# First graph layer: the pick of node values per edge in steps of eight edge tiles in place of four

## The chip, the cores and the metric

The kernel runs on 1 core of one Trainium2 chip. The metric is device time in microseconds (us). Engines are named as the profile names them: PE is TensorE, DVE is VectorE, ACT is ScalarE, POOL is GpSimd, SP is SyncE, which here only issues DMAs.

## The reference, cut to what matters

Four graph layers follow one another, each behind a layer norm and a relu, on 3125 nodes of 256 numbers and 53125 edges sorted by target. The change lies in the first layer. Of it only this matters:

```
z  = feat @ W                      # 3125 x 2
el = z @ attn_l;  er = z @ attn_r  # one number per node
e  = leaky_relu(el[edge_src] + er[edge_dst], 0.2)
ex = exp(e - segment_max(e, edge_dst)[edge_dst])
out = segment_sum(ex / denom[edge_dst] * z[edge_src], edge_dst) + bias
```

So for each edge three numbers have to be fetched: the two of `z` at its source node and `er` at its target node. In the kernel this fetch is called the pick.

## The kernel before, in words

Nodes lie in 25 tiles of 128 (`NODE_TILES`), edges in 440 items of 128 (`ITEMS`; an edge tile that crosses into another node tile is there once for each). A stage is one `nc.Block()`: each engine has its own list of instructions there, ordered by program order and by semaphores alone, and the engines meet at the end of the block.

The pick is one such stage (L752 to L886). It fetches by multiplying with one-hot matrices. An edge's source node is split into its place in a node tile (0 to 127) and the number of that tile (0 to 24). Both places, of source and target, were stored in DRAM as bf16 rows (`src_rows_d`, `dst_rows_d`) by the first stage. A step takes `CHUNK` = 4 items, 512 edges:

- SP (`load`, L798 to L807) reads the step's 512 source places and its 512 target places, 1 KB each, and writes each to all 128 partitions, into one of four slots of `edge_rows` (`ROW_SLOTS`). Before the load of step t it waits until the places of step t-4 are made (L800).
- DVE (`places`, L851 to L857) compares both rows with the partition's number, which gives two 128 x 512 one-hot matrices in bf16, in one of two slots of `place_ring`. It waits for the row load and for PE's step t-2.
- PE (`pick`, L819 to L831) multiplies, per item, the source one-hot with the node values (three bf16 parts of 25 x 2 columns, added up in PSUM) and the target one-hot with three columns: 16 matmuls per step. It waits for places t, for DVE's multiply t-2 (the PSUM bank) and for ACT's copy t-2.
- POOL (`distance`, L780 to L790) and ACT (`mask`, L755 to L761) make a mask over the 25 node tiles, 1 where the tile is the edge's: POOL subtracts and squares, ACT takes relu(1 - square). There are `MASKS` = 8 slots of masks, and `mask` waits for the multiply eight steps before. ACT also copies the target's three columns out of PSUM (`keep_second`, L763 to L766).
- DVE multiplies PSUM with the mask (`pick`, L859 to L867) and sums over the 25 tiles (`add`, L869 to L872).

DVE's order within a step is written out in `three` (L874 to L877):

```
places(t, ...)
pick(t - 1, ...)
add(t - 2, ...)
```

`edge_rows`, `picked` and `er_parts` lie in the room of `acc`, which the layer doesn't use yet; `off_tile` and `tile_mask` lie in `g_ring`; `place_ring` has its own room, which later stages use too. `sums_rhs` is the right side of the sums of the stage after this one; the stage before this one keeps `mask_rows` and `edge_terms` in it and waits for their stores before it ends (L649).

Three other places are spoken of: the loads of x (L256), 1 KB rows, each to its own partition; the read-back of `tile_col` (L269), one row of 440 numbers in f32, 1760 B, written to all 128 partitions; and, in the fourth layer, DVE instructions on 520 columns (L2215, L2236).

Of the kernel before, what the change touches and what calls it, by code (L numbers as in the profile page):

```python
# [21 lines left out]
P = 128  # L22
# [53 lines left out]
def build(nc, io, out):  # L76
# [51 lines left out]
    with ctx:  # L128
# [502 lines left out]
        with nc.Block() as block:  # L631
# [112 lines left out]

        SPLIT = 512
        SPLITS = ATTR_COLS // SPLIT
        MASKS = EDGE_CHUNKS // SPLITS
        off_tile = flat(g_ring)[:, 0:400].rearrange("p (s k u n) -> p s k u n", s=2, k=2, u=CHUNK)
        tile_mask = flat(g_ring)[:, 400:400 + MASKS * CHUNK * NODE_TILES].rearrange("p (s u n) -> p s u n", s=MASKS, u=CHUNK)
        distances = sem("distances")  # L750

        with nc.Block() as block:  # L752
            @block.scalar
            def _(act):
                def mask(t, slot):  # L755

                    if not (isinstance(t, int) and t < MASKS):
                        act.wait_ge(picks_done, t - (MASKS - 1))
                    act.wait_ge(distances, t * 2 + 2)
                    act.activation(tile_mask[:, slot, :, :], off_tile[:, slot % 2, 1, :, :], ACT.Relu, scale=-1.0, bias=ones[:, 0:1]  # L760
                                   ).then_inc(masks_done, 1)  # L761

                def keep_second(t, slot):  # L763
                    act.wait_ge(vals_ready, t + 1)
                    act.copy(er_picked[:, bass.ds(t * CHUNK, CHUNK), :].rearrange("p u k -> p (u k)"),
                             bank[2 + slot][:, 0:CHUNK * 3]).then_inc(second_kept, 1)  # L766
# [7 lines left out]
                tile_loop(act, EDGE_CHUNKS - MASKS, MASKS, mask_and_keep, first=MASKS)  # L774
                for t in range(EDGE_CHUNKS - MASKS, EDGE_CHUNKS):
                    keep_second(t, t % 2)

            @block.gpsimd
            def _(pool):
                def distance(t, slot):  # L780

                    if not (isinstance(t, int) and t < 2):
                        hold(pool, "pool", masks_done, t - 1)
                    pool.tensor_tensor(off_tile[:, slot, 0, :, :],
                                       hi_col[:, bass.ds(t * CHUNK, CHUNK)].unsqueeze(2).broadcast_to([P, CHUNK, NODE_TILES]),
                                       iota_t[:].unsqueeze(1).broadcast_to([P, CHUNK, NODE_TILES]), ALU.subtract
                                       ).then_inc(distances, 1)
                    pool.wait_ge(distances, t * 2 + 1)
                    pool.tensor_tensor(off_tile[:, slot, 1, :, :], off_tile[:, slot, 0, :, :], off_tile[:, slot, 0, :, :], ALU.mult
                                       ).then_inc(distances, 1)  # L790

                distance(0, 0)
                distance(1, 1)
                tile_loop(pool, EDGE_CHUNKS - 2, MASKS, lambda t, u, rnd: distance(t, u % 2), first=2)

            @block.sync
            def _(sp):
                def load(t, slot, rnd):  # L798
                    if not (isinstance(t, int) and t < ROW_SLOTS):
# [7 lines left out]
                tile_loop(sp, EDGE_CHUNKS - ROW_SLOTS, ROW_SLOTS, load, first=ROW_SLOTS)  # L807

            @block.tensor
            def _(pe):  # L810
                pe.transpose(bank[6][0:NODE_TILES, 0:P], node_vals[:, 2, :], ident[:])
                for b in range(BLOCKS):
                    ins = pe.transpose(bank[4][0:NODE_TILES, b * IPB:(b + 1) * IPB], tile_onehot[:, b, :], ident[0:IPB, 0:IPB])
                ins.then_inc(er_turned_ready, 1)
                pe.wait_ge(er_rows_ready, 1)
                pe.matmul(er_items, er_turned, tiles_turned, start=True, stop=True).then_inc(er_items_ready, 1)
                pe.wait_ge(er_split, 1)

                def pick(t, slot, rnd):  # L819
                    pe.wait_ge(place_ready, t + 1)  # L820
                    if not (isinstance(t, int) and t < 2):
                        pe.wait_ge(picks_done, t - 1)
                        hold(pe, "pe", second_kept, t - 1)
                    for u in range(CHUNK):
                        e = slice(u * P, (u + 1) * P)
                        for part in range(3):
                            pe.matmul(bank[slot][:, u * VALS:(u + 1) * VALS], place_ring[:, slot, 0, e],  # L827
                                      node_parts[:, part, :], start=(part == 0), stop=(part == 2))
                        ins = pe.matmul(bank[2 + slot][:, u * 3:u * 3 + 3], place_ring[:, slot, 1, e],
                                        er_parts[:, bass.ds(t * CHUNK + u, 1), :].rearrange("p a k -> p (a k)"), start=True, stop=True)  # L830
                    ins.then_inc(vals_ready, 1)  # L831
                pick(0, 0, 0)
                pick(1, 1, 0)
                tile_loop(pe, EDGE_CHUNKS - 2, 2, pick, first=2)

            @block.vector
            def _(dve):
# [13 lines left out]
                def places(t, slot, row_slot, rnd):  # L851
                    dve.wait_ge(rows_in[row_slot], rnd * 32 + 32)
                    if not (isinstance(t, int) and t < 2):
                        dve.wait_ge(vals_ready, t - 1)
                    dve.tensor_scalar(place_ring[:, slot, :, :].rearrange("p k e -> p (k e)"),  # L855
                                      edge_rows[:, row_slot, :, :].rearrange("p k e -> p (k e)"),
                                      p_index[:], None, ALU.is_equal).then_inc(place_ready, 1)  # L857

                def pick(t, mask_slot):  # L859
                    slot = mask_slot % 2  # L860
                    dve.wait_ge(vals_ready, t + 1)
                    dve.wait_ge(masks_done, t + 1)
                    if not (isinstance(t, int) and t < 2):
                        dve.wait_ge(reduced, t - 1)
                    dve.tensor_tensor(picked[:, slot, :, :, :], bank[slot][:, 0:CHUNK * VALS].rearrange("p (u v n) -> p u v n", u=CHUNK, v=2),
                                      tile_mask[:, mask_slot, :, :].unsqueeze(2).broadcast_to([P, CHUNK, 2, NODE_TILES]), ALU.mult
                                      ).then_inc(picks_done, 1)  # L867

                def add(t, slot):  # L869
                    hold(dve, "dve", picks_done, t + 1)  # L870
                    dve.tensor_reduce(edge_vals[:, bass.ds(t * CHUNK, CHUNK), 0:2], picked[:, slot, :, :, :], X_AXIS, ALU.add
                                      ).then_inc(reduced, 1)  # L872

                def three(t, u, rnd):  # L874
# [5 lines left out]
                pick(0, 0)  # L880
                three(2, 2, 0)
                three(3, 3, 0)
                tile_loop(dve, EDGE_CHUNKS - 4, MASKS, three, first=4)
                pick(EDGE_CHUNKS - 1, (EDGE_CHUNKS - 1) % MASKS)
                for t in (EDGE_CHUNKS - 2, EDGE_CHUNKS - 1):
                    add(t, t % 2)  # L886


# [1680 lines left out]
```

## Time and profile before

| what | value |
|---|---|
| median of 3 runs | 1856.59 us (1855.64 to 1858.67) |
| profiled execution | 1859.16 us, span 1857.3 us |
| PE busy | 1420.1 us, 76% |
| DVE busy | 1381.2 us, 74% |
| POOL busy | 1020.3 us, 55% |
| ACT busy | 775.4 us, 42% |

The profile is that of one execution. Its times are counted from the start of the span; what lies around the span is 1.9 us. The busy shares are means over stages with different limits, so what follows is read from the pick's own stretch of the span.

### The profile page before, as it was taken

To read this page: it belongs to the slowest core of one execution; us is meant where nothing else is said; L and a number is where in the kernel's file an instruction comes from. 1 tells how busy PE (TensorE), PEld (TensorE's weight loads), DVE (VectorE), ACT (ScalarE), POOL (GpSimd) and SP (SyncE) were. 2 spreads that over 40 slices of the span, in tenths; PEclk is the share of its full clock that TensorE was granted. 3 is DMA by queue.
4 is the path that set the end of the run, shared out by engine and by line. 5 is a ranking of instruction groups with operands and counts; after the bars stand their busy time and mean duration, and the time that the engine had idled before them with its cause. 6 is when DMAs were issued, how large, how long until landed. Compare 5 with 4: busy or idle time off the path is not lost. (4 is left out here: it accounts for less than half of the span.)

```text
span 1857.3 us, 37577 instructions
## 1 busy us (share of the span) xinstructions
PE 1420.1 (76%) x8216; PEld 957.1 (52%) x8216; DVE 1381.2 (74%) x3601; ACT 775.4 (42%) x2476; POOL 1020.3 (55%) x1159
## 2 busy tenths in 40 slices
PE   1755528657787777786773789999999999999887
PEld 1655527534343333333342446676777777767642
DVE  4877777756555555555593876799999999999967
ACT  0433318441111111111152763465655565655555
POOL 3255500037777777777603707577777777777400
PEclk9555555788867787777786899999999999999995
DMA  4267610147777777777624426476766776677522
GB/s 90 54 177 190 187 50 8 40 145 231 219 216 223 227 225 221 217 218 230 198 91 86 115 88 177 131 194 190 198 191 190 194 194 190 193 194 194 148 77 87
DMA packets 324716, 301.31 MB, mean 162 GB/s; under 512 B 169198, under 2 KB 263721, under 8 KB 324544
## 3 DMA queue, kind: packets, MB, share of 16 engines
q1 hardware_dynamic: 265264, 165.22, 31.8%
q0 software_dynamic: 43472, 117.09, 23.2%
q10 hardware_dynamic: 15808, 17.04, 2.8%
q8 instruction: 66, 1.08, 0.2%
q14 instruction: 106, 0.87, 0.2%
HBM read 223.98 MB, written 75.14 MB: 161 GB/s over the span
## 5 line engine op out<-in xcount | busy, mean ns | idle before, releaser
L1958 POOL DMA_INDIRECT arena<-l_table,src_idx x440 | 466.4, 1060 | 214.8 <-issue 98.6
L1218 POOL DMA_INDIRECT arena<-gcn_table,arena x416 | 397.6, 956 | 288.5 <-POOLq L1076 157.9
L1330 PE MATMUL banks<-arena,onehot 128*128 x880 | 363.5, 545 | 150.6 <-DMA arena<-in_edge_attr 61.4
L1380 DVE TENSOR_TENSOR acc<-acc,banks 128x272 f32 x440 | 192.6, 438 | 211.8 <-PE banks L1330 204.2
L1330 PEld LDWEIGHTS banks<-arena,onehot 128*128 128x128 f32 x880 | 194.0, 249 | 291.9 <-issue 264.0
L2130 ACT ACTIVATE x<-banks 128x512 f32<-128x512 f32 (+1 forms) x233 | 138.2, 593 | 275.0 <-PE banks L2037 131.7
L1280 ACT ACTIVATE place_ring<-banks,ones 128x512 bf16<-128x512 f32 x110 | 75.6, 687 | 420.7 <-PE banks L1312 417.2
L2031 PE MATMUL banks<-xr_parts,place_ring 128*128 x1320 | 218.7, 276 | 16.5 <-DMA place_ring<-places_d 8.3
L2176 ACT ACTIVATE x<-arena,wbuf 128x64 f32<-128x64 f32 x880 | 222.3, 341 | 2.3 <-PE banks L2100 1.5
L2331 DVE TENSOR_TENSOR acc<-acc,banks 128x264 f32 x440 | 184.9, 420 | 25.0 <-DVE acc L2331 14.2
L2037 PE MATMUL banks<-arena,ident 128*128 128x260 f32 x660 | 199.8, 385 | 0.0
L2031 PEld LDWEIGHTS banks<-xr_parts,place_ring 128*128 128x128 bf16 x1320 | 125.6, 98 | 79.2 <-issue 25.2
L2206 DVE TENSOR_TENSOR x<-x,tile_col 128x1040 f32<-128x1040 f32 (+2 forms) x123 | 144.7, 1176 | 20.7 <-ACT x L2131 20.7
L1342 DVE TENSOR_SCALAR onehot<-iota_b,place_cols 128x128 f32<-128x128 bf16 x440 | 135.9, 310 | 21.6 <-issue 9.2
L2100 PE MATMUL banks<-x,onehot 128*128 128x264 f32 x448 | 125.9, 402 | 19.2 <-issue 9.7
L827 PE MATMUL banks<-node_parts,place_ring 128*128 128x50 bf16 x1320 | 89.5, 213 | 66.1 <-DVE place_ring L855 51.3
L2226 DVE TENSOR_REDUCE wbuf<-x 128x16 f32<-128x1040 f32 x110 | 135.1, 1228 | 0.0
L2100 PE MATMUL banks<-x 128*128 128x264 f32 x432 | 118.5, 394 | 14.2 <-issue 10.0
L2034 PE MATMUL banks<-we_parts,place_ring 128*128 128x260 bf16 x440 | 120.4, 274 | 0.2 <-DMA place_ring<-attr_parts_d 0.2
L827 PEld LDWEIGHTS banks<-node_parts,place_ring 128*128 128x128 bf16 x1320 | 73.4, 113 | 74.7 <-issue 69.1
L2100 PEld LDWEIGHTS banks<-x,onehot 128*128 128x128 f32 x448 | 81.0, 192 | 45.0 <-issue 33.6
L2037 PEld LDWEIGHTS banks<-arena,ident 128*128 128x128 f32 x660 | 99.8, 190 | 5.3 <-DMA arena<-l_table,src_idx 0.2
(397 smaller groups left out, 2347.8 us busy)
## 6 DMA issues: line engine op xcount, KB each, us to landing
onehots_d<-onehot SPq DMA_DIRECT2D x110, 256.0 KB, 2.7
onehot<-onehots_d SPq DMA_DIRECT2D x56, 256.0 KB
acc<-src_rows_d SPq DMA_DIRECT2D x110, 128.0 KB, 3.7
acc<-dst_rows_d SPq DMA_DIRECT2D x110, 128.0 KB, 4.3
places_d<-place_ring SPq DMA_DIRECT2D x110, 128.0 KB
place_ring<-places_d SPq DMA_DIRECT2D x110, 128.0 KB
place_ring<-attr_parts_d SPq DMA_DIRECT2D x440, 32.0 KB
x<-onehots_d SPq DMA_DIRECT2D x54, 256.0 KB
```

Of the source, the lines that this page charges most:

```text
L827: pe.matmul(bank[slot][:, u * VALS:(u + 1) * VALS], place_ring[:, slot, 0, e], node_parts[:, part, :], start=(part == 0), stop=(part == 2))
L1218: pool.indirect_dma_start(edge_ring[:, e % ROWS_KEPT, 0:FEAT], None, gcn_table, bass.IndirectOffsetOnAxis(ap=edge_src[:, e:e + 1], axis=0) ...
L1330: pe.matmul(bank[u % ACC_BANKS][:, 0:GCN_COLS], onehot[:, u, :], edge_ring[:, bass.ds(slots_at[t % G], 1), :].rearrange("p a f -> p (a f)" ...
L1380: dve.tensor_tensor(into, into, bank[t % ACC_BANKS][:, 0:GCN_COLS], ALU.add).then_inc(added1, 1)
L1958: pool.indirect_dma_start(slots[:, t % SLOTS, :], None, l3_table, bass.IndirectOffsetOnAxis(ap=src_idx[:, t:t + 1], axis=0)).then_inc(rows ...
L2031: pe.matmul(into, places, xr_parts[:, bass.ds(tiles[t // G][t % G], 1), k, :].rearrange("p a f -> p (a f)"), start=(k == 0), stop=False)
L2037: ins = pe.matmul(into, ident[:], slots[:, t % SLOTS, :], start=False, stop=True)
L2100: pe.matmul(bank[5 + t % 3][:, 0:OUT_COLS], onehots_of(q)[:, t % 4, :], weighted[:, t % 8, :], start=True, stop=True).then_inc(collected3, 1)
L2130: act.activation(into[:, :, :, 0:HEAD_DIM], sums[:, :, 0:FEAT].rearrange("p i (h d) -> p i h d", h=HEADS), ACT.Relu)
L2176: act.activation(weighted[:, t % 8, d], slots[:, t % SLOTS, d], ACT.Identity, scale=shares3[:, g % 2, 4 * k + j, hd:hd + 1])
L2206: return dve.tensor_tensor(rows, rows, att_cols.unsqueeze(1).broadcast_to([P, n, L3_COLS]), ALU.mult)
L2331: dve.tensor_tensor(into, into, bank[5 + t % 3][:, 0:OUT_COLS], ALU.add).then_inc(added3, 1)
```

## The change

A step takes 8 items in place of 4 (`PICK`): 55 steps in place of 110, each load a row of 2 KB per partition in place of 1 KB. The four slots of `edge_rows` grow to twice the size and begin at another place in `acc`, `picked` moves within `acc`, the one-hot matrices go to `pick_places` in the room of `sums_rhs`, and there are four mask slots in place of eight, which also is the number of steps that ACT, POOL and DVE unroll in their loops. The order of the instructions and the waits keep their form. `CHUNK` stays for the later stages.

```diff
+        PICK = 8
+        PICK_EDGES = PICK * P
+        PICKS = ITEMS // PICK
+        MASKS = 4
         ROW_SLOTS = 4
-        edge_rows = flat(acc[:])[:, 3072:3072 + ROW_SLOTS * CHUNK_EDGES].bitcast(BF16).rearrange(
+        edge_rows = flat(acc[:])[:, 2704:2704 + ROW_SLOTS * PICK_EDGES].bitcast(BF16).rearrange(
             "p (s k e) -> p s k e", s=ROW_SLOTS, k=2)
+        pick_places = flat(sums_rhs)[:, 0:2 * PICK_EDGES].bitcast(BF16).rearrange("p (s k e) -> p s k e", s=2, k=2)
         place_ring = sb("place_ring", [P, 2, 2, CHUNK_EDGES], BF16)
-        picked = flat(acc[:])[:, 200:600].rearrange("p (s u v n) -> p s u v n", s=2, u=CHUNK, v=2)
+        picked = flat(acc[:])[:, 1500:1500 + 2 * PICK * VALS].rearrange("p (s u v n) -> p s u v n", s=2, u=PICK, v=2)
...
-        MASKS = EDGE_CHUNKS // SPLITS
-        off_tile = flat(g_ring)[:, 0:400].rearrange("p (s k u n) -> p s k u n", s=2, k=2, u=CHUNK)
-        tile_mask = flat(g_ring)[:, 400:400 + MASKS * CHUNK * NODE_TILES].rearrange("p (s u n) -> p s u n", s=MASKS, u=CHUNK)
+        off_tile = flat(g_ring)[:, 0:4 * PICK * NODE_TILES].rearrange("p (s k u n) -> p s k u n", s=2, k=2, u=PICK)
+        tile_mask = flat(g_ring)[:, 4 * PICK * NODE_TILES:(4 + MASKS) * PICK * NODE_TILES].rearrange(
+            "p (s u n) -> p s u n", s=MASKS, u=PICK)
...
-                tile_loop(pool, EDGE_CHUNKS - 2, MASKS, lambda t, u, rnd: distance(t, u % 2), first=2)
+                tile_loop(pool, PICKS - 2, MASKS, lambda t, u, rnd: distance(t, u % 2), first=2)
...
                     for k, d in enumerate((src_rows_d, dst_rows_d)):
                         sp.dma_start(edge_rows[:, slot, k, :],
-                                     d[bass.ds(t * CHUNK_EDGES, CHUNK_EDGES)].unsqueeze(0).broadcast_to([P, CHUNK_EDGES])
+                                     d[bass.ds(t * PICK_EDGES, PICK_EDGES)].unsqueeze(0).broadcast_to([P, PICK_EDGES])
                                      ).then_inc(rows_in[slot], 16)
...
-                    for u in range(CHUNK):
+                    for u in range(PICK):
                         e = slice(u * P, (u + 1) * P)
                         for part in range(3):
-                            pe.matmul(bank[slot][:, u * VALS:(u + 1) * VALS], place_ring[:, slot, 0, e],
+                            pe.matmul(bank[slot][:, u * VALS:(u + 1) * VALS], pick_places[:, slot, 0, e],
                                       node_parts[:, part, :], start=(part == 0), stop=(part == 2))
...
-                    dve.tensor_scalar(place_ring[:, slot, :, :].rearrange("p k e -> p (k e)"),
+                    dve.tensor_scalar(pick_places[:, slot, :, :].rearrange("p k e -> p (k e)"),
                                       edge_rows[:, row_slot, :, :].rearrange("p k e -> p (k e)"),
                                       p_index[:], None, ALU.is_equal).then_inc(place_ready, 1)
...
-                    dve.tensor_tensor(picked[:, slot, :, :, :], bank[slot][:, 0:CHUNK * VALS].rearrange("p (u v n) -> p u v n", u=CHUNK, v=2),
-                                      tile_mask[:, mask_slot, :, :].unsqueeze(2).broadcast_to([P, CHUNK, 2, NODE_TILES]), ALU.mult
+                    dve.tensor_tensor(picked[:, slot, :, :, :], bank[slot][:, 0:PICK * VALS].rearrange("p (u v n) -> p u v n", u=PICK, v=2),
+                                      tile_mask[:, mask_slot, :, :].unsqueeze(2).broadcast_to([P, PICK, 2, NODE_TILES]), ALU.mult
                                       ).then_inc(picks_done, 1)
```

What is left out replaces `CHUNK` by `PICK` and `EDGE_CHUNKS` by `PICKS` in the same way in the other instructions and loops of the stage.

## Rows read from the trace of the kernel before

**Rows 1.** Table by stretches: two stretches; busy us (instructions) per engine, clock, DMA.
```profile
145.00:165.00 20.00, 12.12 (x239) 10.83 (x240) 15.56 (x44) 8.19 (x30) 11.67 (x30) 0.50 0.78 191
285.00:290.00 5.00, 5.00 (x89) 4.19 (x87) 3.68 (x3) 4.50 (x8) 0.00 (x0) 0.50 0.04 10
```

**Rows 2.** Groups of instructions, 85 to 250 us: busy us, mean ns | idle before.
```profile
L784 POOL TENSOR_TENSOR arena<-hi_col,iota_t 128x100 f32<-128x100 f32 x110 | 44.6, 406 | 89.5 <-ACT arena L760 53.6 <-POOLq L631 35.1 <-issue 0.7
L760 ACT ACTIVATE arena<-arena,ones 128x100 f32<-128x100 f32 x110 | 41.6, 378 | 58.8 <-DVE acc L865 48.2 <-POOL arena L789 8.9 <-POOL arena L784 1.7
L865 DVE TENSOR_TENSOR acc<-banks,arena 128x200 f32<-128x200 f32 x110 | 39.6, 360 | 3.8 <-PE banks L829 2.7
```

**Rows 3.** The line of places: ns min/median/max, first and last start in us.
```profile
L855 DVE TENSOR_SCALAR place_ring<-acc,p_index x110: 470/486/680, 93.1 to 244.1; 128x1024 bf16<-128x1024 bf16 x110
```

**Rows 4.** Waits, 85 to 250 us: us in total, times, longest.
```profile
PE banks L827 <- DVE place_ring L855: 51.3, 62, 4.3
...
DVE place_ring L855 <- DMA acc<-dst_rows_d: 31.9, 66, 1.5
```

**Rows 5.** Timeline of DVE and SP, one slot's circle: start, us, engine, line.
```profile
149.94 0.49 DVE L855 TENSOR_SCALAR place_ring<-acc,p_index 128x1024 bf16<-128x1024 bf16 x1 [0.22 <-DMA acc<-dst_rows_d]
...
150.60 0.33 SPq L802 DMA_DIRECT2D acc<-src_rows_d  x1
...
151.02 0.38 SPq L802 DMA_DIRECT2D acc<-dst_rows_d  x1
...
155.36 0.48 DVE L855 TENSOR_SCALAR place_ring<-acc,p_index 128x1024 bf16<-128x1024 bf16 x1 [0.25 <-DMA acc<-dst_rows_d]
```

**Rows 6.** Timeline of the stage's end: the last steps on DVE and PE.
```profile
243.12 0.49 DVE L855 TENSOR_SCALAR place_ring<-acc,p_index 128x1024 bf16<-128x1024 bf16 x1 [0.29 <-DMA acc<-dst_rows_d]
...
243.52 0.36 DVE L865 TENSOR_TENSOR acc<-banks,arena 128x200 f32<-128x200 f32 x1
243.79 0.35 DVE L871 TENSOR_REDUCE arena<-acc 128x8 f32<-128x200 f32 x1
...
243.85 0.28 PE L827 MATMUL banks<-node_parts,place_ring 128*128 128x50 bf16 x3 [0.60 <-DVE place_ring L855]
...
244.06 0.48 DVE L855 TENSOR_SCALAR place_ring<-acc,p_index 128x1024 bf16<-128x1024 bf16 x1
...
244.33 0.18 PE L829 MATMUL banks<-acc,place_ring 128*128 x1
...
244.49 0.18 PE L829 MATMUL banks<-acc,place_ring 128*128 x1
...
244.71 0.37 DVE L865 TENSOR_TENSOR acc<-banks,arena 128x200 f32<-128x200 f32 x1 [0.17 <-PE banks L829]
...
245.94 0.62 DVE L871 TENSOR_REDUCE arena<-acc 128x8 f32<-128x200 f32 x2
```

**Rows 7.** Timeline near the stage's start: the fifth step's dst load, and its places.
```profile
94.33 0.38 SPq L802 DMA_DIRECT2D acc<-dst_rows_d  x1
...
98.65 0.49 DVE L855 TENSOR_SCALAR place_ring<-acc,p_index 128x1024 bf16<-128x1024 bf16 x1 [1.53 <-DMA acc<-dst_rows_d]
```

**Rows 8.** Table by stretches: that load alone, the read-back of `tile_col`, loads of x.
```profile
95.00:97.20 2.20, 1.63 (x37) 1.46 (x34) 2.04 (x6) 1.20 (x5) 1.27 (x4) 0.50 0.73 89
23.40:24.80 1.40, 0.00 (x0) 0.00 (x0) 0.94 (x3) 0.00 (x0) 0.00 (x0) 1.00 0.79 149
5.00:10.00 5.00, 0.00 (x0) 0.00 (x0) 1.25 (x7) 0.00 (x0) 2.85 (x3) 1.00 1.10 355
```

**Rows 9.** Groups of DVE with shapes apart: wider instructions of the same kinds.
```profile
L2215 DVE TENSOR_TENSOR banks<-banks,arena 128x520 f32<-128x520 f32 x55 | 38.5, 701 | 9.4 <-PE banks L2034 8.5
...
L871 DVE TENSOR_REDUCE arena<-acc 128x200 f32 x104 | 36.5, 351 | 0.1
...
L2236 DVE TENSOR_REDUCE own_logits<-x 128x8 f32<-128x520 f32 x12 | 8.3, 695 | 0.4
...
L348 DVE TENSOR_SCALAR keeps<-lasts 110x512 f32<-110x512 f32 x1 | 0.4, 426 | 0.0
...
L1679 DVE TENSOR_SCALAR row_b<-row_b 128x256 f32<-128x256 f32 x1 | 0.3, 294 | 0.1
```

More of the change, by code:

```diff
@@ L764, in keep_second @@
                     act.wait_ge(vals_ready, t + 1)
-                    act.copy(er_picked[:, bass.ds(t * CHUNK, CHUNK), :].rearrange("p u k -> p (u k)"),
-                             bank[2 + slot][:, 0:CHUNK * 3]).then_inc(second_kept, 1)
+                    act.copy(er_picked[:, bass.ds(t * PICK, PICK), :].rearrange("p u k -> p (u k)"),
+                             bank[2 + slot][:, 0:PICK * 3]).then_inc(second_kept, 1)
                 for t in range(MASKS):
@@ L773, in mask_and_keep @@
                     mask(t, slot)
-                tile_loop(act, EDGE_CHUNKS - MASKS, MASKS, mask_and_keep, first=MASKS)
-                for t in range(EDGE_CHUNKS - MASKS, EDGE_CHUNKS):
+                tile_loop(act, PICKS - MASKS, MASKS, mask_and_keep, first=MASKS)
+                for t in range(PICKS - MASKS, PICKS):
                     keep_second(t, t % 2)
@@ L784, in distance @@
                     pool.tensor_tensor(off_tile[:, slot, 0, :, :],
[L785 to L786 removed]
+                                       hi_col[:, bass.ds(t * PICK, PICK)].unsqueeze(2).broadcast_to([P, PICK, NODE_TILES]),
+                                       iota_t[:].unsqueeze(1).broadcast_to([P, PICK, NODE_TILES]), ALU.subtract
                                        ).then_inc(distances, 1)
@@ L806, in _ @@
                     load(t, t, 0)
-                tile_loop(sp, EDGE_CHUNKS - ROW_SLOTS, ROW_SLOTS, load, first=ROW_SLOTS)
+                tile_loop(sp, PICKS - ROW_SLOTS, ROW_SLOTS, load, first=ROW_SLOTS)
             @block.tensor
@@ L823, in pick @@
                         hold(pe, "pe", second_kept, t - 1)
-                    for u in range(CHUNK):
+                    for u in range(PICK):
                         e = slice(u * P, (u + 1) * P)
                         for part in range(3):
-                            pe.matmul(bank[slot][:, u * VALS:(u + 1) * VALS], place_ring[:, slot, 0, e],
+                            pe.matmul(bank[slot][:, u * VALS:(u + 1) * VALS], pick_places[:, slot, 0, e],
                                       node_parts[:, part, :], start=(part == 0), stop=(part == 2))
-                        ins = pe.matmul(bank[2 + slot][:, u * 3:u * 3 + 3], place_ring[:, slot, 1, e],
-                                        er_parts[:, bass.ds(t * CHUNK + u, 1), :].rearrange("p a k -> p (a k)"), start=True, stop=True)
+                        ins = pe.matmul(bank[2 + slot][:, u * 3:u * 3 + 3], pick_places[:, slot, 1, e],
+                                        er_parts[:, bass.ds(t * PICK + u, 1), :].rearrange("p a k -> p (a k)"), start=True, stop=True)
                     ins.then_inc(vals_ready, 1)
@@ L833, in _ @@
                 pick(1, 1, 0)
-                tile_loop(pe, EDGE_CHUNKS - 2, 2, pick, first=2)
+                tile_loop(pe, PICKS - 2, 2, pick, first=2)
             @block.vector
@@ L870, in add @@
                     hold(dve, "dve", picks_done, t + 1)
-                    dve.tensor_reduce(edge_vals[:, bass.ds(t * CHUNK, CHUNK), 0:2], picked[:, slot, :, :, :], X_AXIS, ALU.add
+                    dve.tensor_reduce(edge_vals[:, bass.ds(t * PICK, PICK), 0:2], picked[:, slot, :, :, :], X_AXIS, ALU.add
                                       ).then_inc(reduced, 1)
@@ L882, in _ @@
                 three(3, 3, 0)
-                tile_loop(dve, EDGE_CHUNKS - 4, MASKS, three, first=4)
-                pick(EDGE_CHUNKS - 1, (EDGE_CHUNKS - 1) % MASKS)
-                for t in (EDGE_CHUNKS - 2, EDGE_CHUNKS - 1):
+                tile_loop(dve, PICKS - 4, MASKS, three, first=4)
+                pick(PICKS - 1, (PICKS - 1) % MASKS)
+                for t in (PICKS - 2, PICKS - 1):
                     add(t, t % 2)
```

## The prediction

> **What bounds the kernel now.** I read the slices of the span first, to see that the change lies in one stretch, then the table by stretches, the groups, the waits, and the timeline of single steps. The stage of the first layer's pick runs from its first places instruction at 93.1 us to its last sum, which ends at 245.94 + 0.62 = 246.56 us [rows 3, 6]: 153.4 us in 110 steps, and no other layer's work lies beside it. In it TensorE is busy 12.1 of 20 us, VectorE 15.6, at a granted clock of 0.50 (the lower level, 1.2 GHz), and the DMA engines 0.78 at 191 GB/s [rows 1]. Nobody is full, so something is a round trip. The places instructions start (244.06 - 93.12)/109 = 1.385 us apart, while VectorE's three instructions, where nothing stalls them, start 0.40, 0.27 and 0.27 us after one another, 0.94 us a step [rows 6]. The waits say what is late: places waits 66 times, 31.9 us, for the row load, and TensorE waits 51.3 us for places [rows 4].
>
> The round trip can be followed in one slot. Places of a step ends at 149.94 + 0.49 = 150.43; SP issues that slot's next src load at 150.60 and the dst load at 151.02, 0.59 us after the end; the places that uses them starts at 155.36, 4.34 us after the dst issue, and takes 0.48 [rows 5]. 0.59 + 4.34 + 0.48 = 5.41 us for four slots is 1.35 us a step: this is the 1.385 but for jitter. The stage is bound by the time from issue to landing, over four slots of 4 tiles.
>
> **What the change moves.** Bytes, matmuls and tiles stay; steps go from 110 to 55, each with twice the width. So the question is what one step of 8 tiles costs in three loops, of which the longest counts.
>
> VectorE. Places grows from 1024 to 2048 numbers per partition. Two other instructions of its kind give a slope of (426 - 294)/256 = 0.52 ns and so a fixed part of 426 - 264 = 162 ns [rows 9]; taken off the median 486 ns [rows 3] this leaves 0.316 ns per number, +0.32 us, so 0.81 us (bounds: +0, and +0.49 for a plain doubling). The multiply goes from 200 to 400 numbers, slope (701 - 360)/320 = 1.07 ns from the 520-wide one [rows 2, 9]: +0.21 us. The reduction, (695 - 351)/320 = 1.08 ns [rows 9]: +0.21 us. (Their upper bounds are doublings, +0.36 and +0.35; the slopes are nearer, being the same operations.) VectorE alone: 0.94 + 0.74 = 1.68 us per 8 tiles, against 2 x 1.385 = 2.77 now.
>
> VectorE with TensorE. With two slots, the multiply of step t needs TensorE's step t, which needs places t, which VectorE issues after multiply t-2 and the reduction behind it. Now from the end of places (243.12 + 0.49 = 243.61) TensorE starts after 0.24 us, and the multiply follows 0.86 us after that, at 244.71; one more tile costs 244.49 - 244.33 = 0.16 us [rows 6]. For 8 tiles: 0.24 + 0.86 + 4 x 0.16 = 1.74 us. Before that lie multiply (0.27 + 0.21), reduction (0.27 + 0.21) and places (0.81): 1.77 us. The circle covers two steps: (1.77 + 1.74)/2 = 1.755 us. It is longer than VectorE alone, so about 0.07 us of TensorE shows in each step. I leave the clock at 0.50, as a stretch with TensorE busy for all of its 5.00 us keeps 0.50 too [rows 1].
>
> The loads. Here the trace of before has no row of this shape, so it is bounded from both sides. What SP issues per step is the same pair (0.59 us), now with 256 KB each. In the circle 0.59 + L + 0.81, L being the time from the dst issue to places, four slots give a step of (1.40 + L)/4. If L stays 4.34: 1.435 us, hidden. A load with nothing ahead of it took 98.65 - 94.33 = 4.32 us [rows 7], during which its 262 KB went at 89 GB/s [rows 8], 2.95 us, so some 1.4 us are fixed; if the moving part doubles, L is 7.3 and the step 2.17 us. If all of L doubles, 2.52 us. On the engines: now a 1 KB packet takes 0.78 x 16 x 1024/191 = 67 ns [rows 1]. The step's 16 packets per engine, of 2 KB, take between 67 ns (nothing for length) and 134 ns (all for length) each; I take 100 ns, the middle, because of two broadcasts that ran alone: 1 KB rows took 0.73 x 16 x 1024/89 = 134 ns a packet, the read-back of the 440 tile numbers, rows of 1760 B, 0.79 x 16 x 1760/149 = 149 ns [rows 8]: 1.72 times the bytes in 1.11 times the time. What slows these reads is mostly paid per packet: all 128 partitions read one place. At 100 ns and the share of now (0.78) a step needs 2.05 us; at the 1.10 of the loads of x [rows 8] 1.45 us.
>
> The Trainium skill speaks against this term: the page "DMA: Bandwidth & Descriptors", Specifications, puts line rate at transfers of 512 B and up, so a 1 KB row would have nothing to gain from being 2 KB. The loads of x, 1 KB rows at 355 GB/s [rows 8], agree with it; the broadcasts at 89 and 191 GB/s do not, for they are below that rate at the same row length. By the rule a packet of 2 KB takes twice a packet of 1 KB; that is the first rival.
>
> I take 1.9 us a step: between the 1.755 of VectorE with TensorE, which is the floor, and the 2.05 of the loads at today's share.
>
> Off the path: GpSimd does two operations per step of 0.41 us now [rows 2], at most 2 x 0.81 = 1.62 us doubled, under 1.9; ScalarE's mask at most 0.76 us. Four masks in place of eight shorten the lead, but a mask may start when the multiply four steps earlier is done, some 7 us ahead of its use; I cost this at nothing, and it would show as VectorE waiting for ScalarE. If GpSimd's were late, its 1.62 us doubled would set the step, still under 1.9. The addresses cost nothing: the barrier before the stage has emptied that room.
>
> The sum: first places stays at 93.12, as VectorE's split before it sets it and not a load. The fifty-fifth starts 54 x 1.9 = 102.6 us later, at 195.7. The drain is longer: places 0.81, TensorE 1.74, multiply 0.48, two reductions 0.48 + 0.56 = 4.07 us (now 2.50). End 199.8 in place of 246.56: -46.8 us. Everything behind it moves up unchanged. The profiled execution took 1859.16 us with a span of 1857.3, so 1812.4 there; the median of the runs is 1856.59, and 46.8 less is 1809.8, say 1810 us.
>
> **The rivals.** What a measurement of this kernel tells from no change is about 0.2%, 3.7 us. Stage end is 93.12 + 54 x step + 4.07.
>
> A: the moving part of a load goes with the bytes. For it: 355 GB/s with 1 KB rows [rows 8], which nothing per packet held up; against it: 1760 B at 149 GB/s. L 7.3, step 2.17: end 214.4, -32 us, 1824 us; with all of L doubled (2.52) -13 us, 1843 us. This is what would follow from the rule of the Trainium skill above.
>
> B: the stage is already at the rate that these broadcasts can have, 191 GB/s, and the round trip only shows it. 524 KB at 191 GB/s are 2.75 us a step: end 245.7, -0.9 us, 1856 us, no change. For it: the loads keep L near 4.3 us whether one is in flight [rows 7] or nearly four [rows 5]; against it: a share of 0.78 where 1.10 was seen.
>
> C, slower: 128 reads of one 2 KB place, with all engines in step as in the broadcasts alone, keep the rate of the 1760 B read, 149 GB/s [rows 8]. 524 KB take 3.52 us a step: end 287.3, +41 us, 1897 us. It decides from 2.77 us a step on, 189 GB/s. For it: twice as large lumps let the engines meet at the same row more often; against it: with several loads in flight the rate now is twice that of one alone.
>
> D: the granted clock rises to the upper level (2.4 GHz), because TensorE's gaps shrink. Its 1.50 us become 0.75, VectorE alone remains, 1.68 us: end 187.9, -59 us, 1798 us, if the loads allow it. Against it: the 0.50 of the full stretch.
>
> **How the numbers follow.** Forecast (steps of 1.755 to 2.05 us, 1802 to 1818 us) 0.55; A (2.05 to 2.6 us, 1818 to 1847 us) 0.27; B 0.05; C 0.05; D 0.08. The range takes in the forecast, the part of A up to 2.4 us a step (1836 us) and the upper end of D: 1799 to 1836 us. Faster: forecast, A and D, 0.90; within 0.2%: most of B, 0.04; slower: C and what B spills, 0.06.
>
> **What would show it.** After: 55 places, multiplies and reductions of about 0.81, 0.57 and 0.56 us; places to places 1.9 us; VectorE's idle before places for the load falls far below 31.9 us, and a wait of the multiply for TensorE appears; the share of the DMA engines near 0.85 with 270 GB/s. Wrong, if the load wait per step grows beyond 0.5 us (A, with L over 6 us), if the rate stays at 190 GB/s (B) or falls (C), if the clock is at 1.00 (D), or if the places instruction costs 1 us.

## The result, and the profile after

The changed kernel takes 1803.14 us (median of 4 runs, 1802.27 to 1803.76) against 1857.13 us (1855.64 to 1858.67) for the kernel before in the same comparison: a ratio of 0.9712 [0.9698, 0.9726], 54 us less. The forecast was 1810 us with a range of 1799 to 1836 us. Two later comparisons of the same pair gave 0.9703 [0.9682, 0.9725] and 0.9709 [0.9692, 0.9725].

The profiled execution has a span of 1800.8 us in place of 1857.3, so 56.5 us less. Nearly all of it lies in the stage of the pick: its last sum ended at 246.56 us [rows 6] and ends now at 190.68 + 1.03 = 191.71 us, 54.85 us earlier; the other 1.65 us lie behind it, and two later profiles of the same kernel differ by more than that from the first. First the stretch that answers to the first line of [rows 1] (busy us and instructions of PE, PEld, DVE, ACT, POOL; then granted clock, DMA share, GB/s):

```profile
145.00:165.00 20.00, 16.30 (x366) 15.25 (x364) 19.23 (x36) 7.29 (x24) 13.85 (x24) 1.00 0.95 299
```

VectorE is nearly full, 19.23 of 20 us in place of 15.56, and the DMA engines move 299 GB/s at a share of 0.95 where they moved 191 at 0.78. The clock's 1.00 in this row is not borne out by the matmuls on either side of the stage; the last section shows that. The groups of 85 to 195 us, the answer to [rows 2] (busy us, mean ns of one | idle before it):

```profile
L860 DVE TENSOR_SCALAR arena<-acc,p_index 128x2048 bf16<-128x2048 bf16 x55 | 41.1, 749 | 1.0 <-DMA acc<-dst_rows_d 0.7
L789 POOL TENSOR_TENSOR arena<-hi_col,iota_t 128x200 f32<-128x200 f32 x55 | 37.2, 676 | 61.8 <-POOLq L631 35.1 <-ACT arena L765 26.6
L870 DVE TENSOR_TENSOR acc<-banks,arena 128x400 f32<-128x400 f32 x55 | 31.5, 572 | 4.4 <-PE banks L834 2.7
...
L876 DVE TENSOR_REDUCE arena<-acc 128x400 f32 x48 | 26.8, 559 | 0.0
```

The line of places, the answer to [rows 3], and the waits of the same stretch, the answer to [rows 4]:

```profile
L860 DVE TENSOR_SCALAR arena<-acc,p_index x55: 741/745/935, 93.8 to 187.9; 128x2048 bf16<-128x2048 bf16 x55
its engine sat idle before it (us, times) until:
  DMA acc<-dst_rows_d: 0.7, 3
```
```profile
PE banks L832 <- ACT xr_parts L770: 12.0, 26, 0.5
...
PE banks L832 <- DVE arena L860: 7.3, 7, 4.8
```

VectorE waited 31.9 us for loads; 0.7 us is left. Its multiply waits 2.7 us for TensorE (L870 above), as it did before the change [rows 2], so this sign, which the prediction named, tells nothing. What TensorE waits for at L832 is put down to ScalarE's copy. But the copy that it needs is that of two steps before, which ends at 141.86 + 0.18 = 142.04 us in the timeline below, and TensorE starts at 143.71, 0.25 us after places ends; so places still releases it. Two steps of VectorE and the first and last matmul of the step between (the answer to [rows 5]; start, us, engine, line), and the stage's end, the answer to [rows 6]:

```profile
141.75 0.57 DVE L870 TENSOR_TENSOR acc<-banks,arena 128x400 f32<-128x400 f32 x1 [0.19 <-PE banks L834]
141.86 0.18 ACT L770 COPY xr_parts<-banks 128x24 f32 x1 [0.83 <-PE banks L834]
...
142.24 0.56 DVE L876 TENSOR_REDUCE arena<-acc 128x400 f32 x1
...
142.72 0.74 DVE L860 TENSOR_SCALAR arena<-acc,p_index 128x2048 bf16<-128x2048 bf16 x1
...
143.38 0.56 DVE L870 TENSOR_TENSOR acc<-banks,arena 128x400 f32<-128x400 f32 x1
...
143.71 0.28 PE L832 MATMUL banks<-node_parts,arena 128*128 128x50 bf16 x3 [0.47 <-ACT xr_parts L770]
...
144.34 0.74 DVE L860 TENSOR_SCALAR arena<-acc,p_index 128x2048 bf16<-128x2048 bf16 x1
...
144.96 0.18 PE L834 MATMUL banks<-acc,arena 128*128 x1
...
145.19 0.57 DVE L870 TENSOR_TENSOR acc<-banks,arena 128x400 f32<-128x400 f32 x1
...
187.90 0.74 DVE L860 TENSOR_SCALAR arena<-acc,p_index 128x2048 bf16<-128x2048 bf16 x1
...
190.68 1.03 DVE L876 TENSOR_REDUCE arena<-acc 128x16 f32<-128x400 f32 x2
```

The circle of VectorE and TensorE is there as the prediction drew it: multiply at 141.75, reduction, places from 142.72 to 143.46, TensorE from 143.71, next multiply of that bank at 145.19. That is 3.44 us for two steps, 1.72 us a step. VectorE alone would go from 142.72 to 144.34, 1.62 us. The steps alternate between about 1.62 and 1.82 us. The second kind shows little as waiting: the multiply at 143.38 begins 0.08 us before places ends, the one at 145.19 begins 0.11 us after it, and most of the difference is that lost overlap. Over the stage the step is (187.90 - 93.82)/54 = 1.742 us.

### The profile page after: what moved, and what is told of

Its sections match the earlier page's. It is cut to its first block and busy times, and to the rows that moved or that the text cites. A ratio compares the mean times of both kernels' runs of the same rounds, so it can differ in the third digit from the quotient of the medians.

```text
span 1800.8 us, 36006 instructions
## 1 busy us (share of the span) xinstructions
PE 1407.1 (78%) x8216; PEld 955.0 (53%) x8216; DVE 1357.9 (75%) x3436; ACT 750.7 (42%) x2366; POOL 996.6 (55%) x1049
## 5 line engine op out<-in xcount | busy, mean ns | idle before, releaser
L2105 PEld LDWEIGHTS banks<-x 128*128 128x128 f32 x432 | 77.2, 189 | 35.8 <-issue 24.8
L832 PE MATMUL banks<-node_parts,arena 128*128 128x50 bf16 x1320 | 78.2, 213 | 21.8 <-ACT xr_parts L770 12.0
```

The source lines that it names most:

```text
L2105: pe.matmul(bank[5 + t % 3][:, 0:OUT_COLS], onehots_of(q)[:, t % 4, :], weighted[:, t % 8, :], start=True, stop=True).then_inc(collected3, 1)
```

## The experiments

Theory: before, the loads' round trip over four slots set the step; the change halves the number of trips per byte, and what is left is the circle of VectorE and TensorE. Rivals: the loads are bound by the bytes or by the rows' length; or a load's time goes with its bytes.

### Eight slots for the rows, steps of four tiles

The kernel before, with eight row slots in place of four; beside that only their place in `acc` moves, to make room:

```diff
-        ROW_SLOTS = 4
+        ROW_SLOTS = 8
...
```

> The kernel before, steps of 4 tiles and rows of 1 KB kept, with 8 row slots in place of 4. Round-trip theory (a step is the largest of: (0.59 + L + places)/slots, the two-step circle of VectorE and TensorE, VectorE alone): the loads' circle falls to under 0.9 us even at L = 6 us, the circle of VectorE and TensorE takes over, (0.27 + 0.27 + 0.49 + 1.10)/2 = 1.07 us; steps of 1.07 to 1.15 us, about -31 us, 1826 us. Row-length theory (the 2 KB rows made the bytes faster, 1 KB rows end at 191 GB/s): steps stay at 1.385 us, 1857 us. Instruction theory (half as many VectorE instructions made the gain): 1857 us too.

Measured: 1829.78 us (1828.36 to 1832.32), ratio 0.9878 [0.9857, 0.9898]. The step is (218.3 - 92.2)/109 = 1.157 us in place of 1.385. A stretch of it, and the wait of VectorE that is left:

```profile
145.00:165.00 20.00, 14.00 (x275) 12.46 (x274) 17.48 (x54) 9.48 (x36) 13.69 (x35) 0.50 0.81 235
```
```profile
DVE acc L865 <- PE banks L829: 14.3, 55, 0.4
```

VectorE no longer waits for loads; it waits for TensorE. So the round trip did bound the stage, at unchanged rows of 1 KB, and 191 GB/s was no limit (rival B): 235 follow from slots alone. The 25 us of 1855 are clear of the noise, but they are only about half of the gain: per eight tiles 2.31 us, against 1.742.

### Two slots in the changed kernel

```diff
-        ROW_SLOTS = 4
+        ROW_SLOTS = 2
```

> The changed kernel with 2 row slots in place of 4, so as many bytes in flight as before the change. Round-trip theory: (0.60 + L + 0.75)/2 with L of 4.3 to 5.1 us gives steps of 2.8 to 3.2 us per 8 tiles, as slow as before the change or slower: 1860 to 1882 us. Row-length theory: the rows are as long as in the changed kernel, so most of the gain stays, 1803 to 1815 us. Instruction theory: all of it stays, 1803 us.

Measured: 1866.27 us (1860.54 to 1868.48), ratio 1.0062 [1.004, 1.0084], slower than before. The step is 2.92 us. The wait of VectorE, and one slot's circle in the timeline:

```profile
DVE arena L860 <- DMA acc<-dst_rows_d: 63.9, 36, 3.0
```
```profile
145.60 0.75 DVE L860 TENSOR_SCALAR arena<-acc,p_index 128x2048 bf16<-128x2048 bf16 x1 [2.15 <-DMA acc<-dst_rows_d]
...
146.96 0.39 SPq L807 DMA_DIRECT2D acc<-dst_rows_d  x1
...
151.58 0.75 DVE L860 TENSOR_SCALAR arena<-acc,p_index 128x2048 bf16<-128x2048 bf16 x1 [2.38 <-DMA acc<-dst_rows_d]
```

The places of that slot ends at 146.35, SP issues dst at 146.96, and 4.62 us later its places starts: L is 4.62 us here, for twice the bytes of the 4.34 us before. The circle formula of the prediction gives (0.61 + 4.62 + 0.75)/2 = 2.99 us from these rows, against the mean of 2.92; so its form holds in a run in which it decides. Rival A's premise falls: L doesn't go with the bytes, here with two pairs on the way at most. The issues and their median landing say the same (count, KB each, us from issue to landing), for the kernel before and for this one:

```profile
acc<-dst_rows_d SPq DMA_DIRECT2D x102, 128.0 KB, 4.3
```
```profile
acc<-dst_rows_d SPq DMA_DIRECT2D x55, 256.0 KB, 4.4
```

### Rows of 2 KB with steps of four tiles

The kernel before, but each load brings 2 KB rows, and a slot serves two steps:

```diff
-                                     d[bass.ds(t * CHUNK_EDGES, CHUNK_EDGES)].unsqueeze(0).broadcast_to([P, CHUNK_EDGES])
+                                     d[bass.ds(t * 2 * CHUNK_EDGES, 2 * CHUNK_EDGES)].unsqueeze(0).broadcast_to([P, 2 * CHUNK_EDGES])
...
+                    half = slice(slot * CHUNK_EDGES, (slot + 1) * CHUNK_EDGES)
...
-                                      edge_rows[:, row_slot, :, :].rearrange("p k e -> p (k e)"),
+                                      edge_rows[:, row_slot, :, half],
```

> The kernel before, steps of 4 tiles, but its loads are those of the changed kernel: 2 KB rows for 8 tiles, four slots, each slot used by two steps. Round-trip theory: the loads' circle is (0.59 + 5.1 + 1.5)/4 = 1.8 us per two steps and hidden, steps of 1.07 to 1.15 us, about 1826 us, the same as with 8 slots of 1 KB. Row-length theory: 1826 us here, but not with 8 slots of 1 KB. Instruction theory: 1857 us.

Measured: 1828.58 us (1826.08 to 1831.4), ratio 0.9862 [0.984, 0.9885], a step of 1.158 us, the same as with eight slots of 1 KB rows. So the length of the row by itself isn't the gain: either way of doubling the room for loads (2 MB in place of 1 MB) takes them off the path, and then steps of four tiles end at 1.157 us.

### Each partition reads its own row

The kernel before, with each partition's 1 KB taken from a place of its own in another DRAM tensor; the numbers picked are then not those of the reference:

```diff
-                                     d[bass.ds(t * CHUNK_EDGES, CHUNK_EDGES)].unsqueeze(0).broadcast_to([P, CHUNK_EDGES])
+                                     terms_d.rearrange("k n -> (k n)")[bass.ds(t * 1920 + k * 1024, P * CHUNK_EDGES)].rearrange("(p e) -> p e", p=P)
```

> The kernel before, where each partition reads its own 1 KB row of a DRAM tensor (terms_d) in place of all partitions reading one row; the numbers that are picked are therefore not those of the reference. If reading one place is what makes L 4.3 us: packets near the 51 ns of the loads of x in place of 67, L falls to 2.2 to 3 us, the loads' circle to (0.59 + 2.6 + 0.49)/4 = 0.92 us, and the steps to 1.07 to 1.15 us, about 1826 us. If L is the latency of a load whatever it reads: steps stay at 1.385 us, 1857 us.

Measured: 1832.64 us (1829.8 to 1838.53), ratio 0.9895 [0.9867, 0.9924]. Its issues:

```profile
acc<-terms_d SPq DMA_DIRECT2D x215, 128.0 KB, 2.2
```

And the src loads of the kernel before (those of dst stand above, at 4.3):

```profile
acc<-src_rows_d SPq DMA_DIRECT2D x101, 128.0 KB, 3.6
```

Landing takes 2.2 us in place of 3.6 and 4.3 for the same 128 KB, and with that the four slots suffice: the step is (218.9 - 90.2)/109 = 1.181 us. So up to about half of a load's time goes with all 128 partitions reading one place. The run reads another tensor as well, so that the one place alone does it is not shown, and why a broadcast lands so late was not found out.

### Steps of four tiles with everything deeper

The kernel before with eight row slots and four slots for one-hot matrices and PSUM banks; VectorE's order is places t, multiply t-2, sum t-3, so that the circle with TensorE is loose:

```diff
-                    if not (isinstance(t, int) and t < 2):
-                        dve.wait_ge(vals_ready, t - 1)
+                    if not (isinstance(t, int) and t < 4):
+                        dve.wait_ge(vals_ready, t - 3)
...
-                    pick(t - 1, (u - 1) % MASKS)
-                    add(t - 2, u % 2)
+                    pick(t - 2, (u - 2) % MASKS)
+                    add(t - 3, (u - 3) % 2)
```

> The kernel before with 8 row slots of 1 KB rows, and with four slots for places and PSUM, steps of 4 tiles kept. Nothing is wider; only the two circles are opened. VectorE alone remains, 0.94 us a step: (1.157 - 0.95) x 109 = 23 us less than with 8 row slots alone, about 1807 us, ratio 0.974 to 0.977, which makes the part of the gain that needs wider instructions (2 x 0.945 - 1.62) x 55 = 15 us. If 1 KB rows end near 240 GB/s: 262 KB take 1.09 us a step, about 1823 us, ratio 0.983. If the fixed parts of VectorE's instructions were the whole difference between 4 and 8 tiles: no gain over 8 row slots, 1830 us.

Measured: 1828.79 us (1824.75 to 1830.11), ratio 0.9847 [0.9829, 0.9864], a step of (212.7 - 92.4)/109 = 1.104 us. The 1807 us expected for VectorE alone did not come: VectorE waits for loads again. That wait, and SP's issues in the timeline:

```profile
DVE arena L856 <- DMA acc<-dst_rows_d: 9.6, 29, 0.8
```
```profile
150.73 0.33 SPq L803 DMA_DIRECT2D acc<-src_rows_d  x1
151.15 0.38 SPq L803 DMA_DIRECT2D acc<-dst_rows_d  x1
151.79 0.33 SPq L803 DMA_DIRECT2D acc<-src_rows_d  x1
...
152.98 0.33 SPq L803 DMA_DIRECT2D acc<-src_rows_d  x1
```

SP waits for no slot between 100 and 200 us; it simply takes 1.06 and 1.19 us for each pair. So a loop of issues is next in line at four tiles: either that, or the rate of 1 KB rows. The next run tells them apart.

### One issue a step in place of two

The same, with src and dst rows in one DRAM tensor and one DMA that brings both:

```diff
-        dst_rows_d = dram("dst_rows_d", [ITEMS * P], BF16)
-        src_rows_d = dram("src_rows_d", [ITEMS * P], BF16)
+        rows_d = dram("rows_d", [2, ITEMS * P], BF16)
...
+                    sp.dma_start(edge_rows[:, slot, :, :],
+                                 rows_d[:, bass.ds(t * CHUNK_EDGES, CHUNK_EDGES)].unsqueeze(0).broadcast_to([P, 2, CHUNK_EDGES])
+                                 ).then_inc(rows_in[slot], 16)
```

> Steps of four tiles, eight row slots, four slots of places and of sums, as in deep4, but src and dst rows lie in one DRAM tensor and one DMA per step brings both (two runs of 1 KB per partition). Theory (in deep4 the step of 1.103 us is SP's own issuing of two loads, 1.06 us a step): one issue takes 0.4 to 0.6 us, so VectorE (0.95 us a step) or the circle decides: 0.95 to 1.02 us a step over 110 steps, 9 to 17 us less than deep4, 1812 to 1820 us, ratio about 0.976 to 0.981. Rival (rows of 1 KB can't come faster than the 235 to 240 GB/s seen in slots8 and deep4): 262 KB at 240 GB/s is 1.09 us, the step stays at 1.09 to 1.10 us and the time at 1828 us, ratio 0.985, and VectorE still waits some 0.1 us a step for its load.

Measured: 1819.48 us (1818.13 to 1821.09), ratio 0.9795 [0.9779, 0.981], a step of (206.2 - 93.1)/109 = 1.038 us. Its stretch, SP's wait for a free slot, and the line of places:

```profile
145.00:165.00 20.00, 15.25 (x302) 13.62 (x300) 19.96 (x58) 8.40 (x39) 13.44 (x38) 0.50 0.79 248
```
```profile
SPq L802 <- DVE arena L855: 37.3, 82, 0.7
```
```profile
L855 DVE TENSOR_SCALAR arena<-acc,p_index x110: 471/566/633, 93.1 to 206.2; 128x1024 bf16<-128x1024 bf16 x110
```

Now SP waits for slots (37.3 us), no wait of VectorE for a load is left, and VectorE is busy for 19.96 of 20 us. The bound was SP's issuing, and rows of 1 KB come at 248 GB/s without being late. VectorE's step is 1.038 and not 0.95 us because places takes 566 ns in the middle in place of 486. The timeline shows why:

```profile
150.90 0.35 POOL L790 TENSOR_TENSOR arena<-arena 128x100 f32<-128x100 f32 x1
150.90 0.63 DVE L855 TENSOR_SCALAR arena<-acc,p_index 128x1024 bf16<-128x1024 bf16 x1
...
151.93 0.35 POOL L790 TENSOR_TENSOR arena<-arena 128x100 f32<-128x100 f32 x1
...
152.00 0.56 DVE L855 TENSOR_SCALAR arena<-acc,p_index 128x1024 bf16<-128x1024 bf16 x1
```

Each of the two places starts with GpSimd's multiply under way (the first only just), and ends 0.28 us after that one's end (151.25 to 151.53, and 152.28 to 152.56). In this run 96 of the 110 places start with 230 ns or more of a GpSimd instruction still to run, and every one of them ends 280 to 285 ns after it, by the trace's nanoseconds; in the kernel before there are 12 such places, which end 281 to 284 ns after. (The 230 ns are only the cut by which they were counted.) So places is held up by GpSimd's instruction, and this run's steps fall so that it happens nearly every time.

Even so, four tiles end at 2 x 1.038 = 2.08 us per eight, against 1.742. Of these 0.34 us GpSimd's hold makes up 2 x 0.08 = 0.16; the rest, and some more that the circle costs at eight tiles, are VectorE's fixed parts per instruction, which wide steps save and which none of these deeper versions gives back.

### Steps of eight tiles with everything deeper

The changed kernel with four slots of one-hot matrices and PSUM and VectorE's order as in the deep version of four tiles (the edits are of the same form):

> The changed kernel with four slots in place of two for the one-hot places and for both PSUM results, and VectorE one step further ahead (places t, multiply t-2, sum t-3). It opens the circle of VectorE and TensorE; the loads keep four slots of 2 KB rows. If that circle (1.72 us a step in the trace) is what bounds the changed kernel: VectorE alone remains, 1.62 us a step, 54 x 0.12 = 6.6 us less, about 1796 to 1797 us; if the loads' circle, (0.60 + 5.1 + 0.75)/4 = 1.61 us, binds at the same place, 1.65 to 1.70 us a step and 2 to 5 us less. If VectorE's own instructions, lengthened by GpSimd, set the step: no change.

Measured: 1799.03 us (1795.48 to 1803.62), ratio 0.9685 [0.967, 0.9701], and the changed kernel again beside it:

> The changed kernel again, on the chip of the two others, for the comparison: 0.971 of the time before.

Measured: 1799.24 us (1795.98 to 1806.03), ratio 0.9703 [0.9682, 0.9725]. Then both once more, beside the kernel of the next experiment:

> deep once more, on the chip of the two runs with one DMA per step: 1.69 us a step and a ratio of 0.968 to 0.970 to the kernel before, for the comparison with deep_one.

> The changed kernel once more beside deep: ratio 0.970 to 0.972; if the circle VectorE-TensorE (1.72 us against 1.62 to 1.69 us a step) decides in the changed kernel, it is 2 to 6 us slower than deep; if its 0.1 us a step is hidden elsewhere, the two are the same within 2 us.

Measured: the deep version 1803.0 us (1796.58 to 1809.16), 0.9702 [0.9677, 0.9728]; the changed kernel 1803.12 us (1794.96 to 1805.33), 0.9709 [0.9692, 0.9725]. The steps are 1.694 and 1.695 us in the two profiles of the deep version and 1.726 and 1.725 us in those of the changed kernel (1.742 in the first), so the deep version is 0.03 us a step shorter, 1.7 us in all, which the times don't resolve. A stretch of the deep version (its second run) and its waits for loads, of which the second is that of the fourth slot (`place_ring`):

```profile
145.00:165.00 20.00, 16.87 (x376) 15.71 (x374) 19.43 (x37) 6.40 (x24) 14.41 (x24) 0.50 0.99 308
```
```profile
DVE arena L862 <- DMA acc<-dst_rows_d: 3.6, 4, 1.7
...
DVE place_ring L862 <- DMA acc<-dst_rows_d: 0.6, 2, 0.3
```

Two places of it in the same stretch:

```profile
158.38 0.74 DVE L862 TENSOR_SCALAR arena<-acc,p_index 128x2048 bf16<-128x2048 bf16 x1
...
160.00 0.74 DVE L862 TENSOR_SCALAR place_ring<-acc,p_index 128x2048 bf16<-128x2048 bf16 x1
```

VectorE's wait for TensorE is gone, and its step is 1.62 us here and in the median, which is what VectorE alone takes. The mean of 1.695 comes from single steps that wait for a load: 3.6 + 0.6 = 4.2 us, in six of the 55 steps, of which 1.7 before the fifth places of the stage. So waits for loads are back, but in few steps.

### One issue a step with eight tiles

The deep version of eight tiles with one DMA of 512 KB per step (the edit as above).

> deep (steps of eight tiles, four slots of places and of sums) with src and dst rows in one DRAM tensor and one DMA of 512 KB per step. Theory (what is left in deep is the loads' round trip, of which SP's second issue is a part of 0.4 us): the circle of a slot is (0.17 + 5.1 + 0.745)/4 = 1.50 us, below VectorE's own 1.62, so the step comes to 1.62 to 1.65 us in place of 1.694: 2 to 4 us less than deep, ratio about 0.966. Rival (the rate of 2 KB rows ends at about 310 GB/s: 524 KB take 1.69 us): the step stays at 1.69 us, as deep, ratio 0.9685, and VectorE waits for loads as before. A third way: one DMA of double size lands later than two (6 us or more in place of 5.1), and the step is 1.7 us or more.

Measured: 1802.37 us (1799.44 to 1807.62), ratio 0.9703 [0.9682, 0.9723], a step of 1.686 us. Its stretch and its wait:

```profile
145.00:165.00 20.00, 16.88 (x380) 15.79 (x378) 19.19 (x36) 6.68 (x24) 14.79 (x24) 0.50 0.97 312
```
```profile
DVE arena L861 <- DMA acc<-rows_d: 2.8, 8, 0.7
```

Taking an issue away gains nothing here, so the first theory fails. Which of the other two holds is not decided. That 524,288 B at 312 GB/s are 1.68 us, the step, shows no limit, for the rate is the bytes of a step over the step, whatever sets it. The share of 0.97 doesn't show one either: the loads of x had 1.10 [rows 8]. And the landing, in the deep version and with one DMA (us from issue to landing last):

```profile
acc<-dst_rows_d SPq DMA_DIRECT2D x47, 256.0 KB, 5.1
```
```profile
acc<-rows_d SPq DMA_DIRECT2D x46, 512.0 KB, 5.8
```

The one DMA lands later, and with 5.8 us the loads' circle is (0.17 + 5.8 + 0.75)/4 = 1.68 us, the step as well. So either the rate of such rows ends near 310 GB/s, or the round trip over four slots of this size sets the step; a run with more than four slots at eight tiles would tell, and there is none. What is shown is that the bounds lie close together at eight tiles: VectorE alone 1.62 us, the loads 1.61 (deep, (0.60 + 5.1 + 0.75)/4) to 1.68, the circle of VectorE and TensorE 1.72. No version here beats the changed kernel by more than the times resolve.

## Why the prediction was right, step by step

**The bound of before.** Right. Undoing it alone, by slots or by longer rows, takes away 25 to 26 us and all of VectorE's waiting for loads.

**VectorE.** Right in the total: 0.745, 0.572 and 0.559 us where 0.81, 0.57 and 0.56 were forecast, so 1.62 alone where 1.68 was forecast. The slope for places, which came by way of a fixed part read from two f32 instructions, was a little steep: 486 to 745 ns for 1024 more numbers is 0.25 ns a number, not 0.316.

**The circle of VectorE and TensorE.** Right: 1.755 us forecast, 1.72 in the rows shown and 1.742 in the mean of the stage; the difference to the rows is the shorter places. From the end of places to the multiply it was 1.74 us in the forecast and 145.19 - 143.46 = 1.73 in the trace.

**The loads: the step whose size was off.** The forecast took 1.9 us a step, "between the 1.755 of VectorE with TensorE, which is the floor, and the 2.05 of the loads at today's share". The 2.05 has two factors. The packet of 2 KB came out near the forecast, 0.95 x 16 x 2048/299 = 104 ns where 100 was taken, but by luck, as is told below. The share of 0.78 was wrong as a limit: it was a result of the round trip, which left the engines idle, and it rose to 0.95 here and 0.99 in the deep version. At a share of 1.0 16 packets of 104 ns are 1.67 us, below the circle. So the floor was the answer: the term that was too large is the 1.9 us, and the 0.16 us a step between 1.9 and 1.742 is 8.5 us over 54 steps. With the drain of 3.81 us in place of 4.07 and first places 0.70 us later, the forecast of -46.8 becomes -46.8 - 8.5 - 0.3 + 0.7 = -54.9 us, as measured. (First places is no part of the change: it lies at 93.82, 91.60 and 92.13 us in the three profiles of the changed kernel.)

The loads' own circle was sized too small, which cost the forecast nothing. It had L at 4.34 us and came to 1.435. With up to four pairs of 256 KB on the way, the dst load of the changed kernel lands 5.1 us after its issue:

```profile
acc<-dst_rows_d SPq DMA_DIRECT2D x55, 256.0 KB, 5.1
```

(0.59 + 5.1 + 0.75)/4 = 1.61 us, so the loads are hidden behind the circle of VectorE and TensorE by 0.11 us a step only, not by the 0.32 of the forecast.

The reason given for 100 ns, that a packet's time is mostly paid per packet, did not hold in flight: rows of 1 KB took 0.81 x 16 x 1024/235 = 56 ns with eight slots and 0.79 x 16 x 1024/248 = 52 ns with one issue a step, so 2 KB at 104 ns are about twice that. The 67 ns of before were read while the engines waited for work, and 100 is the middle between nothing for length and all for length from there: the two errors cancelled. The Trainium skill's rule on row length, which the prediction set against its own term ("DMA: Bandwidth & Descriptors", Specifications: line rate from 512 B up), agrees with the trace in this: once enough loads are in flight a 2 KB packet costs twice a 1 KB one. That 1 KB rows from one place reach the 299 to 312 GB/s of 2 KB rows, no run shows: the most was 248, with VectorE full. What doesn't follow from it is rival A, for a load's time from issue to landing is another thing than its packets' time on the engines.

**Off the path.** Right: no wait of VectorE for a mask shows in the stage, and GpSimd needs 0.68 + 0.52 = 1.20 us a step, less than the 1.62 of the doubling.

**The rivals.** A fell by L: it needs 7.3 us, and the changed kernel has 5.1. B fell by 299 GB/s. C, the slower one, fell by the same number: the 149 GB/s of a long row read alone is no rate for several in flight. D's sign, a clock of 1.00 (the upper level), stands in the first profile's row of the stretch, but D did not happen: the matmuls on either side of the stage in that profile show that its rows can't be right there (last section), the second profile has 0.50 (the lower level), and the part of TensorE in the circle stayed 1.73 us and didn't halve. Its 1798 us lie about as near to the result as the forecast's 1810, so the time alone would not have told the two apart; the unchanged part of TensorE does. The result lies inside the likeliest case's own 1802 to 1818 us.

## What to carry to other kernels

A share of 0.78 on a resource that feeds a round trip is not its ceiling: work out the circle first, and ask of the share only what it would be when the circle is gone. Deeper buffering and wider steps look alike where a round trip bounds the stage (eight slots, or longer rows in four, took 25 to 26 us here), but only wider steps also halve the number of issues, of fixed parts of VectorE's instructions and of waits in the circle with TensorE; the gain was twice as large for these reasons. Depth and one issue a step took 39 us at four tiles (1819.5 against 1858.5), so 16 us are left that only wider steps gave here. And when one bound is taken away, list the next ones with their numbers: here VectorE, the loads and the circle lay within about 0.1 us, so taking away any one of them was worth nothing that the times show.

## What the runs showed of the hardware

- Loads of 1 KB rows broadcast from one place in DRAM to 128 partitions land after 3.6 us (src) and 4.3 us (dst), and 128 rows of the same length from places of their own after 2.2 us. The bytes hardly matter between 4.3 us for 128 KB (four slots, before) and 4.4 for 256 KB (two slots); in the changed kernel, four slots of 256 KB at 299 GB/s, it is 5.1.
- Two issues of SP take 1.06 to 1.19 us in a loop with its waits (deep version of four tiles), though each shows 0.33 to 0.38 us there. Where steps are near 1 us, this is a bound of its own.
- VectorE's places instruction (bf16, 1024 numbers, 486 ns in the middle in the kernel before) is held up by a GpSimd instruction that is running when it starts: counting those with 230 ns or more of it left, places ended 280 to 286 ns after its end in each of 153 cases (the kernel before and the five runs with steps of four tiles; 96 of the cases are those of the run with one issue a step).
- A clock of 1.00 in a row of the profile need not have been granted. The stretch of 145 to 165 us has 1.00 (2.4 GHz) in the first profile of the changed kernel and 0.50 (1.2 GHz) in the second:

```profile
145.00:165.00 20.00, 16.60 (x376) 15.56 (x373) 19.31 (x36) 7.51 (x24) 13.52 (x24) 0.50 0.97 309
```

In the first profile, two stretches behind the pick, both with 1.00, and the matmuls of L489 in each:

```profile
293.00:299.00 6.00, 5.57 (x17) 3.95 (x17) 5.71 (x25) 3.02 (x8) 0.00 (x0) 1.00 0.06 22
300.00:313.00 13.00, 12.01 (x52) 7.15 (x50) 12.76 (x55) 10.05 (x25) 0.00 (x0) 1.00 0.26 90
```
```profile
L489 PE MATMUL banks<-ident,arena 128*128 128x128 f32 x8 | 2.6, 431 | 8.6 <-ACT arena L476 8.6
```
```profile
L489 PE MATMUL banks<-ident,arena 128*128 128x128 f32 x18 | 3.9, 297 | 0.2 <-ACT arena L476 0.2
```

And the same line in the kernel before, from 50 to 85 us, at a recorded 0.50:

```profile
50.00:85.00 35.00, 30.20 (x150) 29.46 (x150) 30.33 (x159) 19.86 (x50) 0.53 (x2) 0.50 0.15 43
```
```profile
L489 PE MATMUL banks<-ident,h 128*128 128x128 f32 x50 | 16.7, 438 | 13.8 <-ACT h L476 13.6
```

438 ns is what this matmul takes at 0.50, and 297 at 1.00. In the first profile of the changed kernel it takes 438 ns from 50 to 85 us and 431 from 293 to 299 us, and 297 from 300 us on, though every row there says 1.00; the clock's record in that trace begins at 299.6 us, in the others at 35 to 39 us. TensorE is busy for 5.57 of the 6.00 us in the stretch before the matmuls get faster. So by its matmuls the first profile ran at the lower level on both sides of the stage, and the 1.00 in the stage is most likely a gap in the record as well. This fits the stage itself: the matmuls of L832 and L834 take 213 and 181 ns in both profiles, and the steps 1.742 and 1.726 us. What narrow matmuls would take at the upper level no run here shows.
